# First attention in products of 64 rows, with a reordered beginning and an earlier bound for each pair of heads

### What does this kernel compute?

```python
x = x + _L0_attn_ref(_layernorm(x), Wqkv, bqkv, Wo, bo)      # here
x = x + _L0_ffn_ref(_layernorm(x), W1, b1, W2, b2)           # W1, W2 made ternary
x = x + _L1_attn_ref(_layernorm(x), Wq, Wk, Wv, Wo)          # linear attention, causal
x = x + _L1_ffn_ref(_layernorm(x), w_gate, w_up, w_down)

def _L0_attn_ref(x, Wqkv, bqkv, Wo, bo):
    qkv = (x @ Wqkv.T + bqkv).reshape(b, n, H, -1).transpose(0, 2, 1, 3)
    q, k, v = jnp.split(qkv, 3, axis=-1)
    scores = jnp.einsum('bhqd,bhkd->bhqk', q, k) / k.shape[-1] ** 0.5
    attn = jax.nn.softmax(scores, axis=-1)
    out = jnp.einsum('bhqk,bhkd->bhqd', attn, v)
    return out.transpose(0, 2, 1, 3).reshape(b, n, -1) @ Wo.T + bo
```

### What does the change do?

In the attention every product of the stream has 64 rows, except the sums of squares for the maxima, the bound, the sums for the ternary threshold and for the output's bias, and the values of the last two steps. The values of a step are computed by halves of the 128 keys: two products on opposite halves of the rows, one for each head, then the scores of a later step, then the two products on the other halves. The second two wait on a semaphore for the first two. Projections are made two outputs at a time: 16 products on one assignment of the row halves, then (after a semaphore, and not before the next step) 16 on the other. What a block's fill holds is shifted accordingly, and slots, not single products, are handed out over the steps. The scores of the next pair wait for other evictions, and ScalarE makes the next pair's bound after the pair's last exponential but one instead of after its last. VectorE's slabs are dealt out anew over the blocks.

In the beginning the loads of x are issued in another order, and statistics, keys, values, squares and maxima are interleaved in another order on TensorE, ScalarE and VectorE, with the maxima chunk by chunk. The last part of the bound goes to ScalarE at the start of the attention. WO0 is loaded in eight parts at another place.

The core of the diff; definitions of the same bodies under new names, and the new shares of the slabs, are left out:

```diff
     an_mm = sem("an_mm")
     an_ev = sem("an_ev")
@@ -304,11 +305,12 @@
             e.wait_ge(d_x[0], 16)
             load_x(1)
             load_v(e, 0)
+            load_x(2)
             e.wait_ge(d_x[1], 16)
-            load_x(2)
             load_x(3)
+            e.wait_ge(d_x[2], 16)
+            load_pair(e, 1)
             e.wait_ge(d_x[3], 16)
-            load_pair(e, 1)
             load_v(e, 1)
...
-            e.wait_ge(c_one, 1)
-            stats(0)
-            for tc in range(NT):
-                if tc + 1 < NT:
-                    stats(tc + 1)
+            def keys(tc):
                 e.wait_ge(l_app, tc + 1)
...
-                if tc == 0:
-                    e.wait_ge(d_wv[0], 16)
-                for tt in range(4 * tc, 4 * tc + 4):
+
+            def values(t0, t1):
+                for tt in range(t0, t1):
+                    if tt == 0:
+                        e.wait_ge(d_wv[0], 16)
...
-            e.wait_ge(ak_ev, 2 * NT)
-            for j in range(8):
-                if j % 4 == 0:
-                    e.wait_ge(n_sq, j // 4 + 1)
-                if j >= 2:
-                    e.wait_ge(an_ev, j - 1)
-                e.matmul(PKQ[:, (j % 2) * 512:(j % 2) * 512 + 512], BLK[:, :],
-                         (KS, QS)[j // 4][:, (j % 4) * 512:(j % 4) * 512 + 512],
-                         start=True, stop=True).then_inc(an_mm, 1)
+
+            def squares(tc):
+
+                if tc < 2:
+                    e.wait_ge(l_w, tc + 3)
+                else:
+                    e.wait_ge(an_ev, 2 * tc - 2)
+                for w, (SRC, PN) in enumerate(((KS, PM), (QS, PE2))):
+                    e.wait_ge(n_sq0, 2 * tc + 1 + w)
+                    e.matmul(PN[tc % 2][:, :], BLK[:, :], SRC[:, tc * 512:(tc + 1) * 512],
+                             start=True, stop=True).then_inc(an_mm, 1)
+
+            e.wait_ge(c_one, 1)
+            stats(0)
+            keys(0)
+            stats(1)
+            values(0, 4)
+            keys(1)
+            stats(2)
+            stats(3)
+            values(4, 6)
+            keys(2)
+            squares(0)
+            values(6, 7)
+            keys(3)
+            squares(1)
+            values(7, 8)
+            squares(2)
+            values(8, 9)
+            squares(3)
+            values(9, 13)
             e.wait_ge(g_mx, 1)
             e.matmul(PKQ[:, 0:2], ONES_F[:, :], MX2[:, :], start=True, stop=True).then_inc(ag_mm, 1)
+            values(13, 16)
...
-                if tc > 0:
-                    values(tc - 1)
-            values(NT - 1)
+
+            means(0)
+            factors(0)
+            means(1)
+            factors(1)
+            values(0, 4)
+            means(2)
+            factors(2)
+            means(3)
+            values(4, 5)
+            factors(3)
+            values(5, 13)
             e.wait_ge(g_mx, 2)
             e.activation(NRED[:, 10:11], NRED[:, 10:11], AF.Ln)
-            e.drain()
-            e.activation(NRED[:, 11:12], NRED[:, 10:11], AF.Exp, scale=0.5)
-            e.drain()
-            e.activation(NEGC[0][:, :], NRED[:, 11:12], AF.Copy, scale=-1.0)
+            values(13, 16)
             e.drain()
...
+            def squares(tc):
+                e.drain()
+                for dst, src in ((KS, KP[0]), (QS, QP[0])):
+                    e.tensor_mul(dst[:, tc * 512:(tc + 1) * 512], src[:, tc * 512:(tc + 1) * 512],
+                                 src[:, tc * 512:(tc + 1) * 512]).then_inc(n_sq0, 1)
+
+            def maxima(tc):
+                for w, PN in enumerate((PM, PE2)):
+                    e.wait_ge(an_mm, 2 * tc + 1 + w)
+                    e.reduce_max(NRED[:, 4 * w + tc:4 * w + tc + 1], PN[tc % 2][:, :],
+                                 axis=AX.X).then_inc(an_ev, 1)
...
-            keys(NT - 1)
+
+            square(0)
+            e.wait_ge(d_b, 16 * 5)
+            e.tensor_scalar_mul(BQ8[:, :], BQ[:, :], 0.125)
             e.drain()
-            e.tensor_mul(KS[:, :], KP[0][:, :], KP[0][:, :]).then_inc(n_sq, 1)
-            e.tensor_mul(QS[:, :], QP[0][:, :], QP[0][:, :]).then_inc(n_sq, 1)
-            for j in range(8):
-                e.wait_ge(an_mm, j + 1)
-                e.reduce_max(NRED[:, j:j + 1], PKQ[:, (j % 2) * 512:(j % 2) * 512 + 512],
-                             axis=AX.X).then_inc(an_ev, 1)
+            center(0)
+            scale(0)
+            square(1)
+            evict(0, 0)
+            evict(0, 1)
+            squares(0)
+            center(1)
+            scale(1)
+            square(2)
+            evict(1, 0)
+            evict(1, 1)
+            square(3)
+            squares(1)
+            center(2)
+            scale(2)
+            center(3)
+            evict(2, 0)
+            scale(3)
+            evict(2, 1)
+            squares(2)
+            maxima(0)
+            evict(3, 0)
+            evict(3, 1)
+            squares(3)
+            maxima(1)
+            maxima(2)
+            maxima(3)
             bound(e)
             e.wait_ge(ag_mm, 1)
             e.reduce_max(NRED[:, 10:11], PKQ[:, 0:2], axis=AX.X)
...
@@ -563,49 +632,52 @@
         pr, qc = divmod(b, NT)
         row = []
         if pr < 7:
-            row = [[("K", 0), ("K", 1), ("K", 2)], [("K", 3), ("Q", 0), ("Q", 1)],
-                   [("NK", 0), ("Q", 2), ("NK", 1), ("Q", 3), ("NK", 2), ("NK", 3)],
-                   [("NQ", 0), ("NQ", 1), ("NQ", 2), ("NQ", 3), ("GB", 0)]][qc]
+            row = [[("K", 0), ("K", 1), ("K", 2), ("K", 3)], [("Q", 0), ("Q", 1)],
+                   [("NK", 0), ("NK", 1), ("NK", 2), ("NK", 3), ("Q", 2), ("Q", 3)],
+                   [("NQ", 0), ("NQ", 1), ("NQ", 2), ("NQ", 3)]][qc]
+        if pr < 4 and qc % 2 == 1:
+            row += [("V", nv), ("V", nv + 1)]
+            nv += 2
+        if pr < 7 and qc == 3:
+            row.append(("GB", 0))
         if b in (7, 23):
             row = [("T", b // 16)] + row
-        if pr < 4:
-            for place_v in ((), (), (5,), (1, 3, 6))[qc]:
-                row.insert(place_v, ("V", nv))
-                nv += 1
         if b == 28:
             row = [("B", 0)]
         FILL.append(row)
     FBASE = [sum(len(r) for r in FILL[:b]) for b in range(NB + 1)]
...
@@ -717,7 +789,7 @@
                 if i >= 2:
                     e.wait_ge(s_exp, i - 1)
                 if qc == 0 and kt == 0 and pr > 0:
-                    e.wait_ge(f_ev, FBASE[b - 2] + 4)
+                    e.wait_ge(f_ev, FBASE[b - 1])
                 for aa in range(2):
...
-            def values(i):
+            def values(i, second):
...
-                e.wait_ge(s_exp, i + 1)
-                if kt == 0:
+                if second:
+                    e.wait_ge(p_half, i + 1)
+                else:
+                    e.wait_ge(s_exp, i + 1)
+                if kt == 0 and not second:
                     if b >= 2:
                         e.wait_ge(po_ev, b - 1)
                     if b >= 1:
                         e.wait_ge(f_ev, FBASE[b])
                 for aa in range(2):
+                    r = 64 * ((aa + kt + second) % 2)
                     v0 = pr * NTT * 192 + kt * 192 + 64 * aa
+                    m = e.matmul(G[b % 2][:, aa * 512:(aa + 1) * 512], V0[r:r + 64, v0:v0 + 128],
+                                 P[i % 4][r:r + 64, aa * 512:(aa + 1) * 512],
+                                 start=(kt == 0 and not second), stop=(kt == NKT - 1 and second))
+                m.then_inc(s_pv if second else p_half, 1)
...
+            def project(px, kind, a, c, r, first, last):
+
+                if kind == "V":
+                    return e.matmul(px, x0s(c, a * 128, 128)[r:r + 64, :],
+                                    WV[1][r:r + 64, c * 512:(c + 1) * 512], start=first, stop=last)
+                return e.matmul(px, kind[r:r + 64, c * 128:(c + 1) * 128],
+                                x0s(c, a * 512, 512)[r:r + 64, :], start=first, stop=last)
 
             def fill(b):
                 nx = b // NT + 1
                 pool = G[(b + 1) % 2]
                 if b > 0:
                     e.wait_ge(po_ev, b)
+                turns = sum(TURNS[:b])
+                has_v = any(k == "V" for k, _ in FILL[b])
                 for j, (kind, a) in enumerate(FILL[b]):
                     n = FBASE[b] + j
+                    px = pool[:, (j % 2) * 512:(j % 2) * 512 + 512]
+                    if kind in ("K", "Q", "V"):
+
+                        if a % 2 == 1:
+                            continue
+                        px2 = pool[:, ((j + 1) % 2) * 512:((j + 1) % 2) * 512 + 512]
+                        if j > 0:
+                            e.wait_ge(f_ev, n)
...
+                        W = {"K": WKP[nx % 2], "Q": WQP[nx % 2], "V": "V"}[kind]
+                        turns += 1
+                        for turn in range(2):
+                            if turn == 1:
+                                e.wait_ge(p_turn, turns)
+                            for c in range(NFC):
```

(146 more changed lines are left out.)

16 lines of the change are left out of this document (3 added, 13 removed).

### What does the profiler show before the change?

The page is one execution under the profiler, slowest core; times in us unless marked ns, Lnnn a source line. Parts: engine busy times, 40 slices in busy tenths (PEclk is TensorE's granted clock), DMA queues, the critical chain, the costliest instruction groups (busy, mean ns, idle before and its releaser), DMA issues.

```text
span 2248.6 us, 29499 instructions; the slowest of 8 cores (2222.7 to 2248.6 us)
## 1 busy us (share of the span) xinstructions
PE 2117.2 (94%) x9812; PEld 811.5 (36%) x9812; DVE 887.7 (39%) x1188; ACT 1109.6 (49%) x1213; POOL 177.3 (8%) x289
## 2 busy tenths in 40 slices
PE   3899999989999999999999998999999999999999
PEld 1322222222222344444444443323223444444444
DVE  3546666756666661111111166734434331111111
ACT  0288788878889543140405026788985231001100
POOL 1011111211122100000000000000000100100001
PEclk8899999999999999999999999999989999999999
DMA  8255477765466645848473600121111744964437
GB/s 101 31 146 152 121 142 155 159 165 162 125 200 223 199 91 162 156 144 150 148 144 102 113 1 21 45 63 22 33 34 36 96 68 75 140 84 75 76 52 108
DMA packets 310703, 242.86 MB, mean 108 GB/s; under 512 B 207648, under 2 KB 273184, under 8 KB 310304
## 3 DMA queue, kind: packets, MB, share of 16 engines
q0 software_dynamic: 111440, 147.87, 33.5%
q1 hardware_dynamic: 199120, 93.12, 17.2%
HBM read 270.83 MB, written 25.69 MB: 132 GB/s over the span
## 4 chain that ended last, share of the span: by engine, by line
PE 79%; ACT 5%; DMA 5%; DVE 3%; issue 2%; DVEq 1%; ACTq 0%; SPq 0%; POOL 0%; POOLq 0%
PE S L1566 14%; PE G L1097 10%; PE S L1085 9%; PE G L739 9%; PE G L1592 7%; PE G L1346 6%; PE S L722 5%; PE S L1321 4%; PE G L759 4%; ACT P L827 3%; PE G L1302 2%; ACT PA L1415 2%; PE S L1053 2%; DMA WSL<-w 1%; PE G L1368 1%
## 5 line engine op out<-in xcount | busy, mean ns | idle before, releaser
L827 ACT ACTIVATE P<-S,NEGC 128x1024 bf16<-128x1024 f32 x512 | 548.7, 1134 | 82.0 <-PE S L722 79.9
L739 PE MATMUL G<-P,V 128*128 128x512 bf16 x1024 | 318.0, 393 | 11.7 <-DVE KP L265 5.8
L1415 ACT ACTIVATE PA<-S,CB 128x1024 bf16<-128x1024 f32 (+1 forms) x320 | 298.0, 987 | 62.6 <-PE S L1321 59.7
L1604 ACT ACTIVATE MASK<-S 128x512 bf16<-128x512 f32 x96 | 57.4, 597 | 363.6 <-PE S L1566 360.5
L722 PE MATMUL S<-QP,KP 64*128 64x512 bf16 x1024 | 204.0, 393 | 26.2 <-ACT P L827 16.1
L1109 ACT ACTIVATE HID<-S,B 128x512 bf16<-128x512 f32 x128 | 86.9, 687 | 285.9 <-PE S L1085 285.7
L1085 PE MATMUL S<-XL,W1S 128*128 128x512 bf16 x1024 | 224.2, 381 | 2.6 <-DMA W1S<-w1b 2.6
L1097 PE MATMUL G<-HID,W2S 128*128 128x512 bf16 x1024 | 221.7, 379 | 4.5 <-ACT HID L1109 4.5
L1346 PE MATMUL G<-PA,V 128*128 128x512 bf16 (+3 forms) x640 | 178.8, 362 | 7.1 <-DVE PA L1464 4.9
L1566 PE MATMUL S<-XL,WGS 128*128 128x512 bf16 x768 | 181.4, 379 | 1.7 <-DMA WUS<-wu 1.5
L1592 PE MATMUL G<-HH,WDS 128*128 128x512 bf16 x768 | 167.9, 382 | 4.8 <-DMA WDS<-wd 2.4
(11 more groups left out here) (180 smaller groups left out, 1960.9 us busy)
## 6 DMA issues: line engine op xcount, KB each, us to landing
WSL<-w POOLq DMA_DIRECT2D x128, 512.0 KB, 5.6
W1S<-w1b SPq DMA_DIRECT2D x32, 1024.0 KB, 6.1
W2S<-w2b SPq DMA_DIRECT2D x32, 1024.0 KB, 8.1
WGS<-wg POOLq DMA_DIRECT2D x12, 1024.0 KB, 8.9
WDS<-wd POOLq DMA_DIRECT2D x16, 768.0 KB, 8.4
WUS<-wu POOLq DMA_DIRECT2D x11, 1024.0 KB, 13.6
RB<-rden SPq DMA_DIRECT2D x64, 128.0 KB, 3.8
w1b<-WTB POOLq DMA_DIRECT2D x32, 256.0 KB, 5.5
```

Source lines behind the costliest of these rows:

```text
L739: m = e.matmul(G[b % 2][:, aa * 512:(aa + 1) * 512], V0[:, v0:v0 + 128], P[i % 4][:, aa * 512:(aa + 1) * 512], start=(kt == 0), stop=(kt = ...
L827: e.activation(P[i % 4][:, :], S[:, (i % 2) * 1024:(i % 2) * 1024 + 1024], AF.Exp, bias=NEGC[pr % 2][:, 0:1]).then_inc(s_exp, 1)
L1415: e.activation(P1[i % 4].rearrange("p (a f) -> p a f", a=2)[:, :, off:512], S[:, (i % 2) * 1024:(i % 2) * 1024 + 1024].rearrange("p (a f) ...
```

### How long did it take before?

| | |
|---|---|
| median of 3 runs | 2272.26 us (2246.21 to 2560.34) |
| profiled execution | 2250.39 us |
| its span, slowest core | 2248.6 us |
| spans of the cores | 2222.7 to 2248.6 us |
| granted TensorE clock, mean of a core | 0.978 to 0.985 |
| busy in the span: PE, ACT, DVE | 94%, 49%, 39% |
| first product of the attention | 111.61 us |
| last exponentials of the attention | 24 from 734.38 us on, 24.43 us busy |

### What happened to the run time?

Change in run time: +0.95%.

The changed kernel is slower by about 1%: 2267.96 us (median of 20 runs) against 2246.25 us (20 runs), ratio 1.0095 with a 95% interval of 1.0077 to 1.0113. The 2272.26 us of the table ahead came from three runs, of which one was disturbed; the comparison uses undisturbed runs alone, and both profiles are of such runs.

The account below looks back on a forecast made before the run. ScalarE's exponentials and, in steps with projections, TensorE were taken to share the limit. Some 50 us from attention and 15 to 20 from the beginning, about 70, bring 2250 to 2180; predicted 2182 us, range 2140 to 2228.

Parts of the forecast that it names:

- The account of the form: Attention steps: entering and leaving the 64-row form loses about 0.10 us each; with everything in 64-row pairs that goes.
- the feared slow case: Attention, mixed streams: 64-row weight loads not hidden, 0.1 us for about five pairs in 512 steps; 2330 us.
- The beginning: Before attention: the new order puts maxima and bound under the value products; 15 to 20 us gained, held back by VectorE.
- the sum for the attention: First attention: some 50 us of ScalarE's idle time and pair-bound waits go, 25 if the new wait always bites.
- one ordinary step: Attention step with two projections on TensorE: 1.29 us before, 1.07 in 64-row pairs; with three projections 1.28 instead of 1.50.
- the wait of the second half of the values for the first: Attention steps: only a score pair lies between the halves; up to 0.1 us lost in part of the steps.
- this bad case: Attention: the second half's wait always bites, so the gain is 25 us, not some 50.
- the middle of the forecast: Whole kernel: 2182 us, from a sum of about 70 us gained; chance 0.80 faster.
- a step of 1.07 us: Attention: three 64-row pairs plus two projections on TensorE, called level with ScalarE's 548.7/512 = 1.07.
- The waits at the bounds of pairs: First attention: ScalarE's waits at pair bounds go, counted within the some 50 us gain.

### Why was the prediction wrong?

The prediction was 2182 us, a gain; the change lost 22 us (2246.25 to 2267.96).

The account of the form was right. Entering and leaving the 64-row form cost about 0.10 us each in the kernel before, and both went: pairs of 64-row products follow each other every 0.22 us, with their weight loads hidden, so that the feared slow case (loads not hidden, 2330 us) didn't come. That 2330 was added up wrongly, too: 154 us more than 2250 and 18 less for the beginning are 2386. The beginning was right as well: foreseen with 15 to 20 us, it gave 20 us where it was put into the old kernel alone (ratio 0.9909; the attention starts 18 us sooner) and moved the attention's start by 13 us in the changed kernel. Why 13 and not 18 is open; on the slowest cores the first values waited for their weights until 51.8 us in the changed kernel, and until 45.8 with the beginning alone.

The step that failed is the sum for the attention: 25 to 50 us of gain, reached by pricing one ordinary step and letting the rest of a block stand. The attention became 35 us longer (640.6 to 675.7, mean of the cores).

The main cause is the hand-off of outputs to VectorE. Intervals of over 1.55 us between the starts of two exponentials cost 96.1 us beyond ScalarE's own pace (about 1.01 us) in place of 44.9, 51 us more on the slowest core, while all other intervals gained only 23. TensorE's stream is in order, so where the next projection must wait for VectorE, the scores behind it wait too, and with two buffers of scores ScalarE stops soon after (TensorE stood 0.92 us in one such step, ScalarE then 1.60). VectorE had no more to do than before, 392 us in place of 393; it was asked at other times.

The change made these waits more and longer in two ways. First, two outputs now end at once and hold both halves of the accumulator, where one was evicted while the other was computed before. This gives a step of 2.71 us and a crowded one of 1.8 behind it in eleven blocks (29.1 us over the pace, 2.3 before). It also gives a step of 2.4 us in the third block of all seven pairs, where a pair of outputs waits for the maxima ahead of it (16.7 us, 3.6 before; in pairs 0 to 3 the other steps of this block gained as much). Second, VectorE's pieces of a weight slab were put ahead of the queries' maxima in four blocks (28.3 us, 9.2 before): TensorE stood 2.9 to 3.6 us in three of them, and each time its granted clock then was 0.50, for 6.7 to 10.1 us.

With these pieces moved behind the maxima alone, the kernel took 12 us less (1.0042 of the kernel before, not 1.0095). That much is shown by a run. The part of the paired outputs is read from the trace, and spacing them did not take it away: with a free step between pairs the wait was gone from its place, but the work crowded other steps (about 1.0065), and with the work spread evenly the wait came back at the next block's beginning (1.0137). An evenly spread kernel with projections one output at a time was not tried, so whether the pairs as such must cost this stays open.

The second loss is the wait of the second half of the values for the first. The prediction saw it: it counted up to 0.1 us in part of the steps, and took 25 us off if it always bit. It takes 0.10 to 0.12 us in every step and counts wherever there are projections: with the projections put between the scores and the second half it was hidden, and some 20 us came back (1.0004). So this bad case came about as priced, and the middle of the forecast was without most of it. The wait had eaten about half of what the form's change gave in the ordinary steps. A smaller misreading stood beside it: a step of 1.07 us was called level with ScalarE, but 1.07 is its busy time for one exponential; without a wait they start every 1.01 us, and so such a step still keeps ScalarE waiting.

The waits at the bounds of pairs were also counted among the gains. Made one step sooner, the bound's step took 3.69 us in pairs 0 to 3, against 3.47 before: ScalarE waits 1.5 to 2.0 us there for VectorE's part of the bound (1.1 before in three of the four). Only in pairs 4 to 6, where that part is ready, did it fall, from 3.28 to 2.01.

Against the new beginning alone, the rest of the change costs some 42 us; the two moves that helped gave 12 and 20 of them back, each by itself. With the slab pieces, the free step and the projections all moved, the kernel ends at 0.9971 of the one before, still above the new beginning alone (0.9909): the 64-row attention as arranged here did not pay in any of these forms.

### What carries over to other kernels?

A step's price says what a steady stretch gains; a block also has its hand-offs, and in an in-order stream each of them stops everything behind it. Before an output's work is paired or batched, look at what the other engine must do between two batches and at which buffers are free meanwhile: both halves of the accumulator filled at once turn an overlapped eviction into a wait. And when a pipeline is split in halves that depend on each other, put enough other work between them (here one pair of products was 0.12 us too little, and a second pair was enough).

### What did the runs show of the hardware?

A pause of TensorE of 2.92 us was followed by a granted clock of 0.50 over 6.8 us (358.8 to 365.6 us), in which pairs took 0.65 us in place of 0.39. The same came after pauses of 3.57 and 2.95 us at that place in two other blocks (0.50 over 10.1 and 6.7 us). With the slab pieces moved, the pauses there were 0.45 to 1.25 us and the granted clock stayed at 1.00. Products of 64 rows on the two halves, for different outputs and with a weight load each, run at 0.22 us a pair in mixed streams of values, scores and projections.
